# Reordering the first stage of a two-layer conditioned transformer kernel

**Trace summary.** The page is one execution under the profiler, slowest core; times in us unless marked ns, Lnnn a source line. Parts: engine busy times, 40 slices in busy tenths (PEclk is TensorE's granted clock), DMA queues, the critical chain, the costliest instruction groups (busy, mean ns, idle before and its releaser), DMA issues.

```text
span 143.2 us, 3277 instructions; the slowest of 8 cores (139.8 to 143.2 us)
## 1 busy us (share of the span) xinstructions
PE 129.0 (90%) x1270; PEld 112.2 (78%) x1270; DVE 83.3 (58%) x172; ACT 76.9 (54%) x138; POOL 65.2 (46%) x94
## 2 busy tenths in 40 slices
PE   7999959999876899999999999999559999799991
PEld 6798826679535699999999689789347999799990
DVE  0544455672399833784674986777894157870323
ACT  3000795568844898670749737324438975018700
POOL 4100109961669199640507990103700090967580
PEclk9999985999999999988999899999995999889988
DMA  4799999994002710000230000003000000004102
GB/s 108 202 287 300 276 345 259 325 328 174 7 2 29 206 68 0 0 0 9 68 79 5 0 0 0 5 0 76 5 0 0 0 5 0 2 0 114 37 0 73
DMA packets 5623, 12.15 MB, mean 85 GB/s; under 512 B 584, under 2 KB 3432, under 8 KB 5608
## 3 DMA queue, kind: packets, MB, share of 16 engines
q1 hardware_dynamic: 5608, 11.94, 28.1%
HBM read 11.40 MB, written 0.54 MB: 83 GB/s over the span
## 4 chain that ended last, share of the span: by engine, by line
PE 64%; DVE 10%; issue 9%; ACT 8%; DMA 4%; POOL 3%; SPq 1%; DVEq 0%; ACTq 0%; POOLq 0%
PE b_mlp L645 8%; PE b_hid L398 8%; PE b_att L568 5%; PE b_mlp L654 5%; PE b_hid L402 4%; PE b_att L535 4%; PE b_turn L604 4%; DMA stage<-in_pieces 4%; PE b_hid L390 4%; PE b_att L587 3%; PE b_att L398 2%; PE b_att L575 2%; DVE xn L882 2%; PE b_mlp L456 2%; PE b_turn L409 2%
## 5 line engine op out<-in xcount | busy, mean ns | idle before, releaser
L1068 POOL TENSOR_TENSOR htlo<-hid,hthi 128x256 fp32r<-128x256 f32 x16 | 11.6, 745 | 20.3 <-ACT hthi L768 20.3
L762 ACT ACTIVATE hid<-b_hid,consts 128x256 f32<-128x256 f32 x32 | 13.3, 471 | 10.4 <-PE b_hid L402 8.7
L727 ACT ACTIVATE prob<-prob 128x512 f32<-128x512 f32 x16 | 9.9, 631 | 12.3 <-DVE prob L925 12.3
L918 DVE TENSOR_REDUCE top<-b_att 128x16 f32<-128x1024 f32 x8 | 9.7, 1218 | 2.8 <-PE b_att L568 2.8
L985 DVE TENSOR_TENSOR htlo<-hid,hthi 128x512 fp32r<-128x512 f32 x8 | 7.0, 880 | 6.5 <-ACT hthi L768 6.5
L568 PE MATMUL b_att<-kheads,qt 64*64 64x256 f32 x128 | 9.1, 406 | 1.7 <-DVE kheads L913 1.4
L398 PE MATMUL b_hid<-nrm1hi,w11hi 128*128 128x256 f32 x32 | 8.9, 299 | 1.8 <-issue 1.8
L925 DVE TENSOR_TENSOR prob<-b_att,top 128x512 f32<-128x512 f32 x16 | 10.4, 680 | 0.1
L768 ACT ACTIVATE hthi<-hid 128x512 fp32r<-128x512 f32 x16 | 10.1, 633 | 0.4
L575 PE MATMUL b_att<-consts,prob 128*128 128x128 f32 x64 | 10.0, 306 | 0.3 <-ACT prob L727 0.3
L742 ACT ACTIVATE vpairs<-b_att 64x512 f32<-64x512 f32 x6 | 3.7, 609 | 12.1 <-PE b_att L535 12.0
(11 more groups left out here) (166 smaller groups left out, 356.6 us busy)
## 6 DMA issues: line engine op xcount, KB each, us to landing
stage<-in_pieces SPq DMA_DIRECT2D x8, 512.0 KB, 11.7
ring<-in_pieces SPq DMA_DIRECT2D x5, 512.0 KB, 18.7
wvo<-in_pieces SPq DMA_DIRECT2D x2, 512.0 KB, 13.9
gate<-gates_dram SPq DMA_DIRECT2D x8, 128.0 KB, 3.6
row<-in_rows SPq DMA_DIRECT2D x1, 640.0 KB, 15.4
stage<-in_pieces SPq DMA_DIRECT2D x2, 256.0 KB, 5.2
wqk<-in_pieces SPq DMA_DIRECT2D x1, 512.0 KB, 6.8
xinA<-in_x SPq DMA_DIRECT2D x1, 256.0 KB, 3.0
```

The source lines that it names most:

```text
L727: act.activation(prob[:, t, r], prob[:, t, r], ACT.Exp, scale=SCORE_SCALE[u.layer])\
L762: act.activation(hid[:, jp % 2, e, :], b_hid[jp % 2][:, e * G:(e + 1) * G], ACT.Gelu, bias=c_(f"b1{u.layer}", 2 * jp + e)).then_inc(s["h_f ...
L918: dve.tensor_reduce(top[:, t, :, :].rearrange("p r h -> p (r h)"), b_att[t][:, :].rearrange("p (h k) -> p h k", k=S), AX.X, ALU.max)\
L1068: op = pool.tensor_tensor(ht[1][:, j, :], hid[:, jp % 2, e], raw(ht[0][:, j, :]), ALU.subtract)
```

**Starting point.**

| what | value |
|---|---|
| median of 3 runs | 144.65 us (144.16 to 145.3) |
| the profiled execution: its time, its span | 145.02 us, 143.2 us on the slowest core |
| spans of the 8 cores | 139.8 to 143.2 us |
| TensorE (PE) products busy | 129.0 us, 90% of the span |
| VectorE (DVE) busy | 83.3 us, 58% |
| ScalarE (ACT) busy | 76.9 us, 54% |
| GpSimd (POOL) busy | 65.2 us, 46% |
| chain that ended last | PE 64%, DVE 10%, issue 9%, ACT 8%, DMA 4% |

**Computes.**

```python
# layer 0 (layer 1 has the same shape, with silu(cond) @ Wc + bc giving six chunks: shift, scale, gate, twice)
ss = cond @ w_adaln1.T + b_adaln1
scale, shift = split(ss, 2)
normed = layernorm(x) * (1 + scale[:, None]) + shift[:, None]
q, k, v = (normed @ w.T + b for w, b in ((wq, bq), (wk, bk), (wv, bv)))      # 16 heads
attn = softmax(where(mask, -inf, q @ k.T / sqrt(16)))
x = x + (attn @ v) @ wo.T + bo
normed = adaln(x, cond, w_adaln2, b_adaln2)
x = x + gelu(normed @ w1.T + b1) @ w2.T + b2
```

**Modification.** Three lists of steps are put in another order; no step is added, removed or altered. TensorE turns the first normalised rows before the shift products. VectorE multiplies by the scale before it takes the shift. ScalarE takes the keys before the values, and makes its key head before it loads the sigmoid's table and runs the sigmoid.

```diff
--- before.py
+++ after.py
@@ -657,7 +657,7 @@
                     if u is B1 or t == T - 1:
                         mm.then_inc(s["w2_mm"], 1)
 
-            warm_up(34); first_scale(); first_shift(); turn_normed(0, A0); warm_up(16); keys(A0); values(A0)
+            warm_up(34); first_scale(); turn_normed(0, A0); first_shift(); warm_up(16); keys(A0); values(A0)
             queries(A0); bias_row(0); turn_normed(0, B0); scores(0, A0); adaptive("ada2"); keys(B0); scores(1, A0)
             queries(B0); turn_probs(0, 0, A0); turn_rows("ada2"); values(B0); turn_probs(0, 1, A0)
             turn_probs(1, 0, A0); turn_probs(1, 1, A0); weighted(0, A0); weighted(1, A0); turn_y(0, A0); turn_y(1, A0)
@@ -767,7 +767,7 @@
                 await_last(act, "w2_mm", u)
                 act.activation(ht[0][:, 2 * jp:2 * jp + 2, :], hid[:, jp % 2], ACT.Copy).then_inc(s["h_hi"], 1)
 
-            take_values(A0); take_keys(A0); take_queries(A0); condition(); key_head(A0); split_hi("w10a")
+            take_keys(A0); take_values(A0); take_queries(A0); key_head(A0); condition(); split_hi("w10a")
             split_hi("w10b"); exponent(0, 0, A0); split_hi("w20a"); exponent(0, 1, A0); exponent(1, 0, A0)
             take_keys(B0); take_probs(0, 0, A0); exponent(1, 1, A0); take_probs(0, 1, A0); take_probs(1, 0, A0)
             take_probs(1, 1, A0); split_hi("w20b"); take_queries(B0); take_turned_y(0, A0); take_turned_y(1, A0)
@@ -985,11 +985,11 @@
                 dve.tensor_tensor(ht[1][:, 2 * jp:2 * jp + 2, :], hid[:, jp % 2], raw(ht[0][:, 2 * jp:2 * jp + 2, :]),
                                   ALU.subtract).then_inc(s["h_lo_dve"], 1)
 
-            stats(0, A0); one_plus_scale(); variance(0, A0); normed(0, A0); first_scale(); first_shift()
-            times_scale(0, A0); plus_shift(0, A0); stats(0, B0); mask_row(); variance(0, B0); normed(0, B0)
-            key_heads(A0); times_scale(0, B0); plus_shift(0, B0); take_rows("ada2"); maxima(0, A0); shifted(0, 0, A0)
-            bias_row(0); shifted(0, 1, A0); maxima(1, A0); shifted(1, 0, A0); adaptive("ada2"); shifted(1, 1, A0)
-            key_heads(B0); take_y(0, A0); take_y(1, A0); residual(0, A0); stats(1, A0); variance(1, A0); maxima(0, B0)
+            stats(0, A0); one_plus_scale(); variance(0, A0); normed(0, A0); first_scale(); times_scale(0, A0)
+            first_shift(); plus_shift(0, A0); stats(0, B0); mask_row(); variance(0, B0); normed(0, B0); key_heads(A0)
+            times_scale(0, B0); plus_shift(0, B0); take_rows("ada2"); maxima(0, A0); shifted(0, 0, A0); bias_row(0)
+            shifted(0, 1, A0); maxima(1, A0); shifted(1, 0, A0); adaptive("ada2"); shifted(1, 1, A0); key_heads(B0)
+            take_y(0, A0); take_y(1, A0); residual(0, A0); stats(1, A0); variance(1, A0); maxima(0, B0)
             take_rows("c0"); normed(1, A0); adaptive("c0"); shifted(0, 0, B0); shifted(0, 1, B0); take_rows("c1")
             maxima(1, B0); times_scale(1, A0); shifted(1, 0, B0); shifted(1, 1, B0); adaptive("c1"); plus_shift(1, A0)
             norm_lo(1, A0); take_gate("c1"); take_y(0, B0); take_y(1, B0); bias_row(1); take_rows("c2"); adaptive("c2")
```

**Predicted.** The prediction took TensorE (90% busy) to bound the kernel. From 144.65 us it took 1.45 us for the shorter wait and 0.3 us for the clock, giving 142.9 us, range 141.4 to 144.4.

**Outcome.** The kernel now needs 2.6% less time.

| what | before | after |
|---|---|---|
| median of 4 runs | 144.41 us (143.72 to 145.3) | 140.54 us (140.16 to 140.65) |
| ratio, with its 95% interval | 1 | 0.9743 (0.9697 to 0.9788) |
| spans of the 8 cores | 139.8 to 143.2 us | 137.1 to 138.8 us |
| mean granted clock of the cores | 0.932 to 1.000 | 0.972 to 1.000 |
| TensorE products busy, slowest core | 129.0 us | 125.9 us |

The kernel is 3.87 us faster by the medians; the interval of the ratio makes it 3.1 to 4.4 us. The page of the changed kernel, its slowest core (2): engines, then the granted clock in its 40 slices, and the chain that ended last.

What follows compares the result with a forecast made beforehand.

Steps and rivals of the forecast that it cites:

- the size given to the clock: TensorE from 21.8 to 26.0 us: full clock would save 1.7 us; 0.3 us counted, as dips may come elsewhere.
- The key head ahead of the table load: ScalarE's key head moves from 19.49 to about 18.05 us, so TensorE's score products start 1.45 us sooner.
- The earlier turn of the first rows: TensorE's front: mod0A perhaps 0.3 us earlier, but keys still follow the warm-up products ending at 11.30 us; nothing counted.
- Keys ahead of values on ScalarE: VectorE's three key heads start about a microsecond earlier and stop mattering; queries still come last, at 18.0 us.
- The first exponent: ScalarE: its input comes 1.45 us earlier, about 23.7 us, and just fits behind the exponential's table, ready about 23.6.
- the way to a slower kernel that was named as the strongest: Clock drop moves into a longer busy stretch, costing 1.7 us; exponent gives back 1.45: about 146.3 us.

**Why the prediction was right in its direction and wrong in its size.**

The forecast was 142.9 us, with a range of 141.4 to 144.4; measured were 140.54 us. The main cause of the gain: ScalarE made its last masked copy of the keys only behind the load of the sigmoid's table and the sigmoid, which kept TensorE idle for up to 1.90 us; with that step alone moved ahead of the load, the kernel fell from 143.99 to 140.94 us. The gain has two parts of nearly the same size, the wait and TensorE's clock behind it. The step that failed is the size given to the clock, 0.3 us where it was worth 1.6 to 1.8.

- The key head ahead of the table load was to gain 1.45 us of TensorE's wait. Right, and slightly small. The score products come 7.36 us after the first keys' product instead of 9.02, 1.66 us sooner; with the moved load alone it is 7.46 or 7.47 us, 1.56 sooner. The forecast took the wait of one core, 1.74 us, which already stood at a granted clock of 0.81 from 17.5 to 21.5 us; cores 4 to 7, at 1.00 then, waited 1.90.
- Of the 1.7 us that TensorE's low clock behind the wait cost, the forecast counted 0.3 us as saved, since other cores dipped less there and dips might come elsewhere. This step failed. The loss was read about rightly on one core (a granted clock of 0.59 over 4.2 us, 1.7 us; from the scores to the first turned, that is transposed, probabilities this core took 1.86 us more than the fastest), and then discounted. With the wait of the kernel before merely filled with 14 idle products, whose results nothing uses, so that nothing useful started earlier, the clock stayed at 1.00 on all eight cores and the kernel took 142.17 us instead of 143.99, 1.82 us less (ratio 0.9882, 0.9848 to 0.9917). Neither reason for the discount held. The time is that of the slowest core, and in the trace of before the same stretch stood at 0.56 to 0.68 on five of the eight cores, which lost 1.6 to 1.9 us there; only three stood at 0.95 to 1.00, and a core without the loss, such as core 4 with its span of 139.8 us, is not the one that counts. And no dip came elsewhere to make up for it: TensorE's clock falls again later on some cores in either kernel, and about as often: between 30 and 60 us on four cores before and two after, between 96 and 110 us on four and five.
- The earlier turn of the first rows was to gain nothing, as the keys would start where they did. Right. The modulated rows were complete 0.4 us or so earlier (10.42 us on core 2 after, 10.89 on core 3 before), but the keys still start 1.86 or 1.87 us behind the first of the 16 warm-up products, on all cores before and on seven after; on core 2 after it is 2.35 us, as the keys' weights came in later still. With this and the earlier keys kept and only the table load put back, the kernel took 143.94 us, a ratio of 0.9984 (0.9945 to 1.0024).
- Keys ahead of values on ScalarE was to take VectorE's three key heads out of the way, with the queries still last. Right. VectorE's heads are complete at 18.21 us on core 2 after, ScalarE's at 18.99; with the load alone moved, the two end together, at 19.16 and 19.19 us on core 3. The gain is at most the 0.10 us between 7.46 and 7.36.
- The first exponent was to just fit behind the load of its table. Nearly. On core 2 its input was complete at 22.55 + 0.69 = 23.24 us, and it started at 23.76, at the end of the exponential's table load (22.47 + 1.28 = 23.75). This half microsecond costs nothing: TensorE takes the result at 26.06, 7.01 us after the scores, as it does (7.01 or 7.02) where the wait was filled; there, on core 4, the exponent waited 1.09 us for its input and not for its table. So the way to a slower kernel that was named as the strongest, that the exponent gives the gain back and the clock falls in a longer stretch, did not come about.

The sum as it should have been: 1.66 us of wait and 1.58 to 1.64 us of clock (cores 4 to 7), 3.2 to 3.3 us, or 3.5 with the 1.82 us of the filled wait; both lie within the 3.1 to 4.4 us measured. What stays open: the whole change came out at 0.9743 (0.9697 to 0.9788) and the moved load alone, in another set of runs, at 0.9815 (0.9768 to 0.9861). The intervals overlap, and up to the first turned probabilities the traces differ by only 0.1 us. Whether the other two steps bring a few tenths more was not tried side by side.

On the clock, the Trainium skill, "TensorE: Matmul & The Clock Gate" (section "What's actually happening"), says that a gate passes either half or all of the 2.4 GHz pulses, depending on how busy the array has lately been. The fall agrees: read in half microseconds, the clock of a core with the earlier turn and keys but the old table load is 1.00 (2.4 GHz) up to 21.5 us, 0.50 (1.2 GHz) from 22.0 to 25.0 and 1.00 from 25.5 on, and its mean of 0.60 from 21.8 to 26 us is made of both levels; the same 16 products of the condition took 1.08 us on this core and 0.65 on one that kept its clock. The 0.81 of cores 0 to 3 in the profiled execution of before does not agree: it stands in each half microsecond from 18.5 to 21.5 us, and there the measurement decides.

On the table, the Trainium skill, "ScalarE: Activation LUTs" (section "What ACT_TABLE_LOAD costs"), puts a switch at 1.28 us for the load and about 1.38 us for a drain. Every load took 1.28 us in the traces here; a drain is not to be seen, as on core 3 of the kernel before the load began at 18.04 us behind ScalarE's copy of the queries that ended at 18.01, and the sigmoid followed at 19.33. The measurement decides: a switch cost ScalarE 1.28 us here.

**What to carry to other kernels.**

Price a TensorE wait at its own length and, where the rows behind it show the same products at a lower clock, at that loss too; on the metric of the slowest core count this loss in full if most cores have it. A table load belongs behind the step that another engine waits for, as long as the next function on ScalarE has slack. Where a wait can't be removed, idle products in it may be worth trying: here they brought 1.8 us where the whole change brought 3.9, without starting any useful product earlier. And read the clock of every core before discounting a loss that one core shows: the trace of before already had it on five of eight.

**What the runs showed of the hardware.**

That the program does not settle the granted clock after a wait of this length had not been expected. With an equal wait of TensorE of 1.81 us, and the same program, the clock fell on four of eight cores and stayed at 1.00 on the other four; in the kernel before, one of the four cores with a wait of 1.90 us kept it. Where it fell on these twelve cores it cost 1.58 to 1.64 us each time. Read in half microseconds, it fell some 0.6 to 1.6 us after TensorE was at work again: on core 7 of the kernel before, with the wait over at 20.65 us, the clock stood at 1.00 up to 22.0, at 0.77 from there to 22.5 and at 0.50 from 22.5 to 25.5. After waits of 0.24 to 0.35 us at this place it fell on none of 24 cores, in the changed kernel, in the one with the moved load alone and in the one with the filled wait.
